# Value products crossed over two banks around the scores, two units of maxima in flight, low parts divided between VectorE and GpSimd

## The edit

The value sums take two banks, one for a head, instead of four. A step's value products come in two parts: in part 0 the first half of the key rows goes to one head's bank while the second half goes to the other's, and in part 1 they are crossed; part 1 waits for part 0. Part 0 stands ahead of the scores of a step and part 1 behind it, and the units of maxima behind that. `ps_m` gets four banks, and a unit waits for the maxima of the unit before the last instead of the last. The low part of columns 0 to 767 stays with VectorE, and that of columns 768 to 1023 goes to GpSimd. At the end of a pass, ScalarE copies one head's sums and VectorE the other's, and nothing is added. Splitting the queries comes in two parts. The first pass's units come later among the projections, and the next pass's last unit in pass 0 comes a step later.

```diff
+LOWS = 768
...
-    behind = {("k", 2, 0): [0], ("k", 2, 2): [1], ("v", 2, 4): [2], ("v", 2, 5): [3],
-              ("k", 4, 0): [4], ("k", 4, 2): [5], ("v", 4, 8): [6], ("v", 4, 9): [7],
-              ("k", 6, 1): [8], ("k", 6, 2): [9, 10], ("v", 5, 10): [11],
-              ("v", 5, 11): [12], ("v", 6, 14): [13, 14], ("v", 6, 12): [15]}
+    behind = {("k", 2, 2): [0], ("v", 2, 4): [1], ("v", 2, 5): [2], ("k", 3, 0): [3],
+              ("k", 4, 2): [4], ("v", 4, 8): [5], ("v", 4, 9): [6], ("k", 5, 0): [7],
+              ("v", 5, 10): [8, 9], ("v", 5, 11): [10, 11], ("v", 6, 14): [12, 13], ("v", 6, 12): [14, 15]}
...
-        units = []
-        if p + 1 < PASSES and 1 <= j <= 12:
-            first = j - 1 + sum(x < j for x in twice)
-            units = [("max", p + 1, i) for i in range(first, first + 1 + (j in twice))]
-        step = [("scores", k)] + units[:-1] + [("pv", k - 2)] * (k >= 2) + units[-1:]
-        s += step if j else step[::-1]
-        if j == 0 and p in (1, 2):
-            s += [("queries", p + 1)]
+        if j == 0:
+            left = [("max", p + 1, i) for i in range(UNITS2) if p + 1 < PASSES]
+        n = (2 if j < 2 else 1) if p == 0 else 0 if j == 0 else 1 + (j in twice)
+        units, left = left[:n], left[n:]
+        before, behind = [[("pv", k - 2, i)] * (k >= 2) for i in range(2)]
+        scores = [("scores", k)]
+
+        s += scores + before + units + behind if j == 2 else before + scores + behind + units
+        if p in (1, 2) and j < 2:
+            s += [("queries", p + 1, j)]
         if p + 1 < PASSES and j == 13:
             s += [("row", p + 1)]
...
         if p in (1, 2) and j == 8:
             s += [("hidden", p - 1, "spare", "next")]
...
-        ps_m = st.enter_context(nc.psum_tensor("b_m", [P, 2 * BANK], F32))
-        ps_o = st.enter_context(nc.psum_tensor("b_o_ps", [P, 4 * BANK], F32))
+        ps_m = st.enter_context(nc.psum_tensor("b_m", [P, 4 * BANK], F32))
+        ps_o = st.enter_context(nc.psum_tensor("b_o_ps", [P, 2 * BANK], F32))
...
-        def sum_of(s, r):
-            return ps_o[0:HD2 + 1, (2 * s + r) * BANK:(2 * s + r + 1) * BANK]
-        def maxima_in(p, i):
-            return ps_o[:, 2 * BANK:4 * BANK] if p == 0 and i % 2 else ps_m
+        def sum_of(s):
+            return ps_o[0:HD2 + 1, s * BANK:(s + 1) * BANK]
+        def maxima_in(i):
+            return ps_m[:, i % 2 * 2 * BANK:(i % 2 + 1) * 2 * BANK]
...
-        def low_part(dve, b, k):
+        def low_part(e, b, k, at, done):
             rows = KT2[k % NT2][1]
-            dve.wait_ge(p_hi.sem, p_hi.at(b, k + 1))
-            dve.tensor_tensor(pr[0:rows, k % 2, LO, :], pf[0:rows, k % 2, :], f(pr[0:rows, k % 2, HI, :]),
-                              ALU.subtract).then_inc(p_lo.sem, 1)
+            e.wait_ge(p_hi.sem, p_hi.at(b, k + 1))
+            e.tensor_tensor(pr[0:rows, k % 2, LO, at], pf[0:rows, k % 2, at], f(pr[0:rows, k % 2, HI, at]),
+                            ALU.subtract).then_inc(done.sem, 1)
...
             def coarse(p, i, b):
+                pe.wait_ge(mx_made.sem, mx_made.at(b, UNITS2 * p + i - 1))
...
-                    pe.wait_ge(mx_made.sem, mx_made.at(b, UNITS2 * p + i))
...
-            def values(k, b):
+            def values(k, part, b):
                 p, t = divmod(k, NT2)
-                pe.wait_ge(p_hi.sem, p_hi.at(b, k + 1))
-                pe.wait_ge(p_lo.sem, p_lo.at(b, k + 1))
...
+                if part == 0:
+                    pe.wait_ge(p_hi.sem, p_hi.at(b, k + 1))
+                    pe.wait_ge(p_lo.sem, p_lo.at(b, k + 1))
+                    pe.wait_ge(p_rest.sem, p_rest.at(b, k + 1))
...
+                else:
+                    pe.wait_ge(pv_half.sem, pv_half.at(b, 2 * (k + 1)))
+                for i, (a, m) in enumerate(PARTS):
+                    for r in range(2):
+                        s = (r + k + part) % 2
+                        mm = pe.matmul(sum_of(s), v[side(r), slot(2 * (p // 2) + s), a, t, :],
+                                       pr[side(r), k % 2, m, s * BANK:(s + 1) * BANK],
+                                       start=t == 0 and part == 0 and i == 0, stop=t == NT2 - 1 and part == 1 and i == 2)
+                        if part == 0 and i == 2:
+                            mm.then_inc(pv_half.sem, 1)
+                if part == 1:
                     mm.then_inc(pv_done.sem, 1)
...
-                    low_part(dve, b, arg[0] - (kind == "scores"))
+                    low_part(dve, b, arg[0] - (kind == "scores"), slice(0, LOWS), p_lo)
...
-                        dve.tensor_copy(o_more[:, s, :], sum_of(s, 1)).then_inc(o_high.sem, 1)
+                    dve.tensor_copy(o[0:HD2 + 1, 1, :], sum_of(1)).then_inc(o_out[1].sem, 1)
...
-                        pool.tensor_tensor(o[0:HD2 + 1, s, :], o[0:HD2 + 1, s, :], o_more[:, s, :], ALU.add).then_inc(o_sum.sem, 1)
+                elif kind == "scores" and arg[0] or kind == "split":
+                    low_part(pool, b, arg[0] - (kind == "scores"), slice(LOWS, 2 * BANK), p_rest)
```

More of the change, by code:

```diff
@@ L871, in projection_steps @@
         if x == ("k", 0, 2) and not ahead:
-            s += [("queries", 0)]
+            s += [("queries", 0, 0), ("queries", 0, 1)]
         if x == ("k", 1, 2):
-            s += [("queries", 1)]
+            s += [("queries", 1, 0), ("queries", 1, 1)]
     return s + [("row", 0)]
 def attention_steps(last):
-    s = []
+    s, left = [], []
     twice = (3, 6, 9, 12)
@@ L898, in attention_steps @@
             s += [("spread", 2 * (p - 1) + j // 8)]
-        if p == 3 and j == 2:
-            s += [("queries", 0, "next")]
+        if p == 3 and j in (2, 3):
+            s += [("queries", 0, j - 2, "next")]
         if p in (1, 2) and j == 8:
@@ L912, in schedule_b @@
 def schedule_b():
-    tail = [("pv", STEPS - 2), ("pv", STEPS - 1)]
+    tail = [("pv", k, i) for k in (STEPS - 2, STEPS - 1) for i in range(2)]
     ends = [(what, n) for n in (OUTS - 2, OUTS - 1) for what in ("sums", "spread")]
@@ L922, in schedule_b @@
         head = projection_steps(True)
-        s += [(x, b + 1) for x in head[:2]] + [(x, b) for x in tail]
+        s += [(x, b) for x in tail[:2]] + [(x, b + 1) for x in head[:2]] + [(x, b) for x in tail[2:]]
         for i, x in enumerate(ends):
@@ L1013, in cross_attention @@
         h_hi, h_lo = sem("b_h_hi", NCH), sem("b_h_lo", NCH * C)
-        q_in, q_hi, q_lo = sem("b_q_in", 16 * 6 * PASSES), sem("b_q_hi", PASSES), sem("b_q_lo", PASSES)
+        q_in, q_hi, q_lo = sem("b_q_in", 16 * 6 * PASSES), sem("b_q_hi", 2 * PASSES), sem("b_q_lo", 2 * PASSES)
         full, kv_hi, kv_lo = sem("b_full", NP), sem("b_kv_hi", NP), sem("b_kv_lo", NP)
         first_q_in, first_k_in = sem("b_first_q_in", 64), [sem(f"b_first_k_in{i}", 64) for i in range(len(BLOCKS))]
-        ends_in = sem("b_ends_in", 64)
+        ends_in = [sem(f"b_ends_in{i}", 32 * (len(BLOCKS), 1)[i]) for i in range(KV2 // 2)]
         m_full, mx_made = sem("b_m_full", UNITS2 * PASSES), sem("b_mx_made", UNITS2 * PASSES, 1)
@@ L1020, in cross_attention @@
         s_made, exp_done = sem("b_s_made", STEPS), sem("b_exp_done", STEPS, 1)
-        p_hi, p_lo, pv_done = sem("b_p_hi", STEPS), sem("b_p_lo", STEPS, 2), sem("b_pv_done", 2 * STEPS)
-        o_low, o_high, o_sum = sem("b_o_low", OUTS, 2), sem("b_o_high", OUTS, 2), sem("b_o_sum", OUTS)
+        p_hi, pv_half, pv_done = sem("b_p_hi", STEPS), sem("b_pv_half", 2 * STEPS), sem("b_pv_done", STEPS)
+        p_lo, p_rest = sem("b_p_lo", STEPS, 2), sem("b_p_rest", STEPS, 2)
+        o_out = [sem(f"b_o_out{s}", PASSES) for s in range(2)]
         columns, recips, recs_made, spread = (sem(f"b_{k}", OUTS) for k in ("columns", "recips", "recs_made", "spread"))
@@ L1152, in first_keys @@
                         sp.dma_start(f(dst), f(src)).then_inc(first_k_in[block].sem, 16)
+                for s in range(2):
+                    sp.dma_start(f(kx[rest(s)[0], 0, KE, c0:c0 + n]), f(kx[rest(s)[0], 0, KD, c0:c0 + n])).then_inc(ends_in[0].sem, 16)
             def load_attended(b):
@@ L1175, in handle @@
                         load_chunk(b + 1, 0, h_lo.at(b, NCH * C))
-                elif kind == "queries":
+                elif kind == "queries" and arg[1] == 1:
                     p = arg[0]
-                    sp.wait_ge(q_lo.sem, q_lo.at(b, p + 1))
+                    sp.wait_ge(q_lo.sem, q_lo.at(b, 2 * (p + 1)))
                     if p + 1 < PASSES:
@@ L1192, in handle @@
                         if j == NCH - 1:
[L1193 to L1196, removed]
+                            for s in range(2):
+                                sp.dma_start(f(kx[rest(s)[0], 1, KE, :]), f(kx[rest(s)[0], 1, KD, :])).then_inc(ends_in[1].sem, 16)
                 elif kind == "scores" and arg[0] == 0 and b == END:
@@ L1242, in project @@
                 else:
-                    pe.wait_ge(o_low.sem, o_low.at(b, -1))
-                    pe.wait_ge(o_high.sem, o_high.at(b, -1))
```

(49 more changed lines are left out.)

51 lines of the change are left out of this document (20 added, 31 removed).

## What the kernel has to compute

```
x = layernorm(x + self_attention(x))                  # 4 x 256 x 512
x = layernorm(x + cross_attention(x, ctx))            # ctx: 4 x 1601 x 512
x = layernorm(x + ffn(x))

def cross_attention(latents, context):                # 16 query heads, 4 key heads, 96 wide
    hidden = concatenate([context, latents], axis=1)  # 1857 rows
    q = latents @ Wq.T; k = hidden @ Wk.T; v = hidden @ Wv.T
    attn = softmax(q @ k.T / sqrt(96))                # each key head serves 4 query heads
    return (attn @ v) @ Wo.T
```

## Baseline

| what | value |
|---|---|
| time, median of 3 runs | 1993.59 us (1991.67 to 1995.03) |
| profiled execution, its time and its span | 1996.11 us, 1994.3 us |
| busy PE, DVE, ACT, POOL, share of the span | 92%, 64%, 58%, 38% |
| mean granted TensorE clock, share of full | 0.982 |
| L1339 PE, value products, 240 steps | 376.4 us busy |
| L1321 PE, scores, 240 steps | 324.3 us busy |
| L1289 PE, units of maxima of passes 1 to 3, 192 units | 121.6 us busy |
| L1469 ACT, exponential of a step | 1.02 us each |
| L1094 ACT, high part of a step | 1.06 us each |

### Profiler output for the unedited kernel

How to read it: one execution, slowest core, us unless ns; L and a number is a source line. 1 busy time by engine, 2 the same in 40 slices (tenths; PEclk the granted TensorE clock), 3 DMA queues, 4 the chain that set the end, 5 groups by cost and what they waited for, 6 DMA issues and landing times.

```text
span 1994.3 us, 34047 instructions
## 1 busy us (share of the span) xinstructions
PE 1844.7 (92%) x12264; PEld 1487.1 (75%) x12264; DVE 1272.1 (64%) x2241; ACT 1161.7 (58%) x2016; POOL 758.8 (38%) x760
## 2 busy tenths in 40 slices
PE   7999999999999998898989988998989998988988
PEld 5888888888887887666678666687666787665676
DVE  5766666666658314677746777655777556776555
ACT  5765666666666423566753566743666744666621
POOL 5775776767755422012331022230121230123631
PEclk8999999999999999999999999999999999999999
DMA  4111100101102353101123010022001035000220
GB/s 165 27 28 27 53 26 26 53 23 30 42 17 79 145 191 101 25 16 30 30 52 94 1 30 27 22 65 77 12 20 30 20 78 180 12 14 9 83 82 32
DMA packets 68690, 103.35 MB, mean 52 GB/s; under 512 B 9940, under 2 KB 47956, under 8 KB 67800
## 3 DMA queue, kind: packets, MB, share of 16 engines
q1 hardware_dynamic: 68568, 101.68, 16.8%
HBM read 69.58 MB, written 20.99 MB: 45 GB/s over the span
## 4 chain that ended last, share of the span: by engine, by line
PE 38%; DVE 11%; ACT 7%; issue 4%; SPq 2%; DMA 1%; POOL 1%; ACTq 0%; DVEq 0%; POOLq 0%
PE b_o_ps L1339 10%; PE b_s L1321 9%; DVE b_mx L1567 4%; DVE b_pr L1100 4%; PE b_m L1361 3%; PE b_m L1289 3%; PE b_o_ps L1255 3%; PE b_s L1259 3%; ACT b_pr L1094 2%; PE b_o_ps L1259 2%; ACT b_pf L1469 2%; PE b_s L1255 2%; DMA b_k_first<-b_kx 1%; SPq L1152 1%; PE b_o_ps L1385 1%
## 5 line engine op out<-in xcount | busy, mean ns | idle before, releaser
L1100 DVE TENSOR_TENSOR b_pr<-b_pf,b_pr 128x1024 fp32r<-128x1024 f32 (+1 forms) x240 | 329.6, 1374 | 141.4 <-ACT b_pr L1094 140.8
L1339 PE MATMUL b_o_ps<-b_pr,b_v 64*97 64x512 f32 x2880 | 376.4, 393 | 14.7 <-DVE b_pr L1100 14.5
L1321 PE MATMUL b_s<-b_q,b_kx 64*128 64x512 f32 (+2 forms) x2400 | 324.3, 396 | 27.9 <-ACT b_pf L1469 24.3
L1339 PEld LDWEIGHTS b_o_ps<-b_pr,b_v 64*97 64x97 f32 x2880 | 239.2, 160 | 110.5 <-issue 22.4
L1469 ACT ACTIVATE b_pf<-b_s 128x1024 f32<-128x1024 f32 (+1 forms) x240 | 245.8, 1024 | 125.9 <-PE b_s L1321 124.2
L1567 DVE TENSOR_REDUCE b_mx<-b_m 128x2 f32<-128x1024 f32 (+1 forms) x224 | 251.1, 1121 | 105.4 <-PE b_m L1289 78.5
L1094 ACT ACTIVATE b_pr<-b_pf 128x1024 fp32r<-128x1024 f32 (+1 forms) x240 | 254.4, 1060 | 100.2 <-PE b_o_ps L1339 98.1
L1321 PEld LDWEIGHTS b_s<-b_q,b_kx 64*128 64x128 f32 (+2 forms) x2400 | 218.8, 182 | 91.0 <-ACT b_pf L1469 44.6
L453 PE MATMUL a_ring<-a_xt,w_a 128*128 128x512 f32 x1128 | 278.5, 398 | 0.0
L453 PEld LDWEIGHTS a_ring<-a_xt,w_a 128*128 128x128 f32 x1128 | 208.9, 191 | 40.8
L509 PE MATMUL a_ring<-a_wo,a_y 128*128 128x512 f32 x768 | 191.6, 398 | 1.3 <-DVE a_y L732 1.3
(11 more groups left out here) (153 smaller groups left out, 3105.7 us busy)
## 6 DMA issues: line engine op xcount, KB each, us to landing
hraw<-in_ctx_t SPq DMA_DIRECT2D x92, 128.0 KB, 2.4
raw_a<-in_w_qkv SPq DMA_DIRECT2D x30, 384.0 KB, 3.2
raw_a<-in_w_o SPq DMA_DIRECT2D x32, 256.0 KB, 2.9
queries<-a_q SPq DMA_DIRECT2D x24, 256.0 KB, 2.0
attended<-b_y SPq DMA_DIRECT2D x32, 192.0 KB, 2.1
y_first<-attended SPq DMA_DIRECT2D x4, 1536.0 KB, 7.0
x_t<-a_xt SPq DMA_DIRECT2D x2, 2048.0 KB, 7.5
b_qraw<-queries SPq DMA_DIRECT2D x32, 128.0 KB, 2.8
```

Source lines behind the costliest of these rows:

```text
L1100: dve.tensor_tensor(pr[0:rows, k % 2, LO, :], pf[0:rows, k % 2, :], f(pr[0:rows, k % 2, HI, :]), ALU.subtract).then_inc(p_lo.sem, 1)
L1321: mm = pe.matmul(ps_s[0:rows, s * BANK:(s + 1) * BANK], kx[at, p // 2, kc, t0:t0 + rows], q[at, p % 2, qc, :], start=i == 0, stop=i == len ...
L1339: mm = pe.matmul(sum_of(s, r), v[side(r), slot(2 * (p // 2) + s), a, t, :], pr[side(r), k % 2, m, s * BANK:(s + 1) * BANK], start=t == 0 a ...
```

## On the chip

New time over old: 1.0032, so close to no change.

The changed kernel takes 2000.81 us (median of 17 runs, 1995.64 to 2006.75) beside 1994.04 us of the kernel before (17 runs, timed alongside). The ratio is 1.0032, with a 95% interval of 1.0023 to 1.0042: it is slower by about 6 us. The prediction was 1948 us, in a range of 1914 to 1978 us.

The account below looks back on a forecast made before the run. TensorE was taken to bound the kernel, so only its waits could shrink: 1993.6 - 70 + 18 + 8 + 3 = about 1952 us, likeliest a little better. The prediction was 1948 us, range 1914 to 1978 us.

Parts of the forecast that it names:

- That TensorE bounds the kernel and its work does not change: Where the change acts, TensorE is 92% busy with unchanged work, so time can only come from its waits.
- The gain of about 70 us: Cross-attention waits saved: most of 34.6 us for maxima, about 20 us for exponentials, about 20 us among the projections.
- the 14.5 us of waits for low parts I leave as they are: Cross-attention waits kept at 14.5 us: VectorE's share falls to about 1.0 us, but part 0 needs it 1.35 us earlier.
- The smaller room: Passes without units have less room for the chain of exponential, high part and low part: some 3 us lost.
- The 8 us for the shift row: In pass 0 the shift row follows directly on the last unit's reduction: about 2 us in each of four batches.
- GpSimd's queue behind the split of hidden rows: GpSimd's low part comes late behind a 5.0 us split; value products wait perhaps 3 us, six times: 18 us.
- The way to a slower kernel that the prediction named: GpSimd and VectorE slow each other in 240 low parts: 120 us lost, about 2040 us; chance of slower 0.09.

## Afterwards

### Why the prediction was wrong

The main cause: the change removed 65 us of TensorE's waits, as forecast, but put the making of the low part on TensorE's path, and TensorE's waits for low parts rose from 14.5 to 85.2 us. Two parts of the change did that, independently. With the low part given back to VectorE alone, the changed kernel took 1941.89 us instead of 2000.81; with the scores put first in each step alone, 1958.17 us; with both, 1897.56 us, 5.0% under the kernel before.

Point by point:

- That TensorE bounds the kernel and its work does not change was right: 1842.3 us busy against 1844.7 us.
- The gain of about 70 us was right. Waits for maxima went from 34.6 us to none (9.4 us of waits for split queries came in their place), waits for exponentials from 24.3 to 2.5 us, waits among the projections from 25.7 to 7.6 us: 65 us from 800 us on.
- The step that failed was "the 14.5 us of waits for low parts I leave as they are". It set the shorter work of VectorE (1.33 to about 1.0 us) against one score product (1.35 us) less of time, and called it even. The runs showed that it is not even, for two reasons. First, the order alone uncovers the low part: with the low part whole on VectorE and the order of the change, TensorE waited 55.5 us for it instead of 14.5. The kernel before already showed this, since all of its 14.5 us stood at the one step of a pass in which the value products came ahead of the scores. Second, the step looked at VectorE's share alone. That share ends after 0.96 us where VectorE goes first (1.11 us in the mean), but GpSimd's 256 columns, begun at the same time, end at 1.54 us, because GpSimd does not go on while VectorE subtracts: with only 8 columns it still took 1.23 us beside VectorE's 1.22 us. The divided low part is later than the whole one, which takes 1.33 us in the mean.
- The smaller room was mis-sized too, apart from GpSimd. The prediction gave 3 us for the passes without units of maxima. With the whole low part on VectorE and the order of the change, 20.1 us of its 55.5 us of waits for low parts fall in those passes, and 10.2 us in single steps without units in the others. The other 25.2 us, in steps with units, it did not count at all: 13.1 us of them are 16 waits of 0.8 us, where VectorE inverts the sums ahead of the low part, which the old order hid. With the scores first as well, 2.3 us of all this are left.
- The 8 us for the shift row, which follows directly on the last unit's reduction in the first pass, were the right mechanism at about half the price: four waits, 4.6 us.
- GpSimd's queue behind the split of hidden rows was the right mechanism, six times 4.0 to 4.2 us, 25.0 us in all, where six times about 3 us were forecast. With that split spread over four steps the kernel took 1973.52 us, 27 us less. But it was one case of more: GpSimd's other work stands ahead of its low part as well, and even with 8 columns left to GpSimd the kernel took 48 us more than with none.
- The way to a slower kernel that the prediction named was that the two engines slow each other in every step, for 120 us. They do slow each other, but most steps hide it: of the 85.2 us of waits for low parts, 21.1 us fall in steps where both subtract at once and 11.4 us in steps where GpSimd's multiplication holds VectorE up. With the low part divided in the kernel before, and nothing else changed, the time rose by 41 us (2034.80 us), and 26.5 of the 42.5 us of waits for GpSimd's share stood behind its other work. So GpSimd's queue was the larger part of the price.
- Left out of the sum was TensorE's granted clock. It was 0.982 in both kernels, by an estimate of share times span 36 us short of full clock each, because the new waits lower it as the old ones did: in the changed kernel, behind a wait of 4.21 us that ends at 1183.55 us, it stood at 0.50, the 1.2 GHz level, to 1186.60 us. Where waits were truly removed it came back: with the first-pass units moved later alone, the kernel before gained 37 us for 21.8 us of waits, at a clock of 0.991. So the forecast gain, had it stood, would probably have been larger than forecast: with the low part whole on VectorE and the scores first, the kernel was 96 us under the kernel before.

Two things stay open. One is how much of the 48 us that GpSimd's 8 columns cost is each of its other tasks; only the split of hidden rows was tried apart, in the kernel with 256 columns. The other is which part of the change took the waits for exponentials away, and how much of the 34.6 us two units in flight would have saved in the old order: neither was tried there. With one unit in flight again, the kernel of 1897.56 us took 2051.54 us.

### What to carry to other kernels

Before dividing a short operation between VectorE and GpSimd, check in a trace whether the two run at once or one after the other, and list what else stands in the second engine's queue in those steps: an engine that takes its work in order brings all of its other work onto the path. Look also for a step in which the old kernel already has the order that you plan for all: its waits there tell the price. When an order is changed to fill one gap, work out the new distance from each producer to its consumer in the steps with the least work between them, not in the mean step. A wait of TensorE can cost more than its length where it also lowers the granted clock; in two pairs of kernels here it was about 1.7 times.

### What the runs showed of the hardware

- GpSimd's subtraction with both inputs in SBUF, beside a VectorE subtraction of the same kind, ends only after it: 1.50 us for 256 columns beside 0.96 us, 0.74 us where VectorE was at other work; 1.23 us for 8 columns beside 1.22 us, 0.20 us else. VectorE is held up the same way where GpSimd is first: behind GpSimd's multiplication and low part, its share took 1.74 us, where it takes 0.96 us with VectorE first.
- The granted clock fell to half behind waits. In two pairs of kernels that differ in the places of the first-pass units alone, 21.8 and 23.5 us of waits went with 15.3 and 12.9 us of TensorE's busy time for the same products, and the time moved by 37 and 38 us (granted clock 0.982 to 0.991, and 0.993 to 0.984).
- Two groups of products into the same two banks, one with the halves crossed, lose 0.3 us where the second waits by a semaphore for the first with nothing between them (1.72 us against 1.40 us).
